# One third of a depthwise convolution moved from VectorE to four diagonal products on TensorE, with the four engines' plans written anew

## The chip, the cores and the metric

The kernel runs on one core of one Trainium2 chip. The metric is the device time of the whole kernel in microseconds (us): the median over runs of the kernel before against the median of the changed one. Engines are called as in the profile: PE is TensorE (PEld its weight loads), DVE is VectorE, ACT is ScalarE, POOL is GpSimd, SP is the engine that issues nearly all DMAs.

## The reference, cut to what matters

64 images go through a patch embedding (197 tokens of 192 channels), one Mamba block, a layer norm, one attention block with a routed low-rank addition, and a second layer norm. All is float32. The convolution that the change touches stands here:

```python
xz = x @ w_in.T
xs, z = jnp.split(xz, 2, axis=-1)                 # 384 channels each
xc = conv_general_dilated(xs.T, w_conv, padding=[(3, 0)], feature_group_count=384)   # 4 taps, depthwise, causal
xs = silu(xc.T)
proj = xs @ w_xproj.T                             # delta_raw, B (16), C (16)
delta = softplus(delta_raw @ w_dt.T + b_dt)
def step(h, inp):                                 # scan over the tokens, 384 channels x 16 states
    h = exp(dt * a) * h + dt * bt * xt
    y = sum_n(ct * h) + d_param * xt
y * silu(z) @ w_out.T
```

## The kernel before

Images are taken two at a time, as a pair (T = 394 tokens), so there are 32 pairs. The 384 inner channels are three chunks of 128. Every pair goes through five stages, and five pairs are under way at a time, each in another stage: e (embedding and the first chunk's input projection), f (the rest of the projections, convolution, silu, softplus), s (the scan), a (the attention block), z (the output projection and second norm). One turn of the loop moves every pair one stage on; it has 24 steps, and the order of each engine's work inside it is written out by hand.

The skeleton of a step n is the scan of stage s. ACT writes two decay factors into PSUM (`decay`, L642), POOL writes the input term (`term`, L556, DeltaX times B), DVE scans twice (`scan`, L877) and multiplies by C (`times_c`, L870), and PE adds four rows of states up by small products with `sumR` (`sums`, L1049, every second step, two steps behind; at the start of a chunk also a product with `diagD`, L1044). Around it stand the entries of the plans: `PE_PLAN`, `ACT_PLAN`, `DVE_PLAN`, `POOL_PLAN` map a step (on ACT a half step, on DVE a third) to words such as `f xz2`, stage and piece of work. The engines run their own lists in order and meet only at semaphores; a step number is a place in a list and no time.

The pieces that matter here:

- `xz0` to `xz5` are the input projections, two products each (L1076, L1077; `xz0` L1068, L1069). 0 to 2 are the convolution's input, 3 to 5 the gate z. They go through one PSUM bank, FB, that `patch0/1`, `bc` and `pv0` to `pv5` also use: the next one starts only when the one before has been copied out.
- For chunks 0 to 2 ACT copies twice out of FB: to `xpad` (L665, L649) and, times the last tap, to `cv` (`tap`, L668, L653). DVE then adds the three other taps (`conv0`, `conv1`, `conv2`, three SCALAR_TENSOR_TENSOR each, L898).
- `silu` on ACT loads a table, applies silu to all of `cv` (L681, gives `xs`) and to z (L683), and loads the other table back (L622). `bc` is the projection of `xs` (PE L1083, ACT copy L716), which goes to HBM and comes back as `rawb`, `Bb` and `Cb`; `abs`, `ep`, `square`, `series`, `small`, `lp`, `large`, `chosen`, `relu`, `dt`, `dtx` make the step size and its product with `xs` out of `rawb`.
- In stage a, `out0/1` (L1105 to L1107) is the Mamba block's output, `stats`, `dev` the norm, `h1T` its transpose (L1115), `gate` router logits and `down` (L1123 to L1128), `gate1`, `gate2` thirteen small DVE instructions that choose the experts, `wr` and `spread` (ACT L764, PE L1134) lay the weights out, `aw` (DVE L986) is their product. `q`, `k`, `v`, the scores `s0` to `s11` (L1162), their maxima (`max`, DVE L991), `t0` to `t11` (L1180), exponentials `e` (ACT L789), `pv` (L1190, copy L798) and the row sums `r` (L1198, L803, L805) follow. `z on` (POOL L562) divides; `proj0/1` (L1093), `res` (DVE L920) and `stats` (L926) are stage z.

## Time and profile before

| | |
|---|---|
| median of 3 runs | 3361.42 us (3356.67 to 3367.79) |
| profiled execution, own time | 3362.56 us |
| its span, first to last instruction | 3360.8 us |
| DVE busy | 3044.2 us, 91% of the span |
| PE busy | 2990.8 us, 89% |
| ACT busy | 2186.5 us, 65% |
| POOL busy | 1751.5 us, 52% |
| mean granted TensorE clock | 0.935 of full speed |

Busy times are the union of the recorded durations on an engine. Consecutive DVE instructions overlap by some 0.09 us in the records, so a sum of work is better taken from one start to the next. Each product of two float32 operands stands in the trace as two MATMUL rows. The lines behind L are those of the kernel before; the changed kernel's lie 5 to 26 higher.

### The profile page before, as it was taken

The numbers are of one execution on the slowest core, as the hardware profiler recorded it, in microseconds if no ns is written. First come the engines' busy times: TensorE is split into PE (matmuls) and PEld (weight loads), VectorE is DVE, ScalarE is ACT, GpSimd is POOL, SyncE is SP. The second block draws the span as 40 slices with busy tenths as digits, with TensorE's granted clock in tenths as the row PEclk, the third lists the DMA queues.
The fourth block names the chain that finished last, engine by engine and source line by source line (L and its number), as shares of the span: only waits on it lengthen the run. The fifth ranks groups of instructions, "written<-read, shape, count | busy, mean of one in ns | idle before, by whom it ended". The sixth has DMA issues, their size and how long they took to land.

```text
span 3360.8 us, 56669 instructions
## 1 busy us (share of the span) xinstructions
PE 2990.8 (89%) x19904; PEld 1769.7 (53%) x19904; DVE 3044.2 (91%) x4381; ACT 2186.5 (65%) x4145; POOL 1751.5 (52%) x996
## 2 busy tenths in 40 slices
PE   3489999999999999999999999999999999999887
PEld 1145555555555555555555555555555555555555
DVE  2889999999999999999999999999999999999872
ACT  2457666766666666766676776666677666676542
POOL 1545556554556555455655555655555565555530
PEclk8689999999999999999999999999999999999777
DMA  3434444334444333444433344442344443334400
GB/s 120 125 76 123 105 120 123 85 87 97 123 102 123 104 85 82 120 105 120 123 91 82 95 123 102 123 108 83 82 118 111 114 123 99 83 86 108 97 4 8
DMA packets 206963, 335.11 MB, mean 100 GB/s; under 512 B 35836, under 2 KB 185436, under 8 KB 202588
## 3 DMA queue, kind: packets, MB, share of 16 engines
q1 hardware_dynamic: 202928, 329.17, 38.7%
q8 instruction: 162, 2.65, 0.4%
q10 hardware_dynamic: 3756, 2.33, 0.2%
q14 instruction: 117, 0.96, 0.1%
HBM read 268.38 MB, written 62.99 MB: 99 GB/s over the span
## 4 chain that ended last, share of the span: by engine, by line
PE 40%; DVE 32%; ACT 16%; issue 10%; POOL 1%; DMA 1%; ACTq 0%; SPq 0%; DVEq 0%; POOLq 0%
DVE u L877 13%; DVE u L870 9%; DVE mpad L991 7%; PE PS L1180 6%; PE PS L1093 5%; PE PS L1190 4%; ACT region L789 4%; PE PS L1049 3%; ACT PS L642 2%; PE PS L1162 2%; PE PS L1198 2%; PE PS L1083 2%; ACT cv L696 2%; PE PS L1076 2%; ACT h L743 1%
## 5 line engine op out<-in xcount | busy, mean ns | idle before, releaser
L556 POOL TENSOR_TENSOR u<-dtxr,Bb 128x788 f32<-128x788 f32 x768 | 1327.7, 1731 | 1331.8 <-DVE u L870 736.3
L877 DVE TENSOR_TENSOR_SCAN u<-PS,u 128x394 f32<-128x394 f32 x1536 | 1454.2, 963 | 86.2 <-ACT PS L642 73.0
L642 ACT ACTIVATE PS<-dtr,negA 128x392 f32<-128x392 f32 x1536 | 901.1, 592 | 559.2 <-DVE u L877 546.5
L870 DVE TENSOR_TENSOR u<-u,Cb 128x788 f32<-128x788 f32 x768 | 796.7, 1037 | 2.1 <-DMA Cb<-scr 2.1
L789 ACT ACTIVATE region<-PS 99x788 f32<-99x788 f32 x384 | 311.5, 834 | 180.2 <-PE PS L1180 178.9
L1162 PE MATMUL PS<-kh,q 32*99 32x197 f32 x3072 | 345.5, 356 | 90.6 <-DVE mpad L991 43.5
L991 DVE TENSOR_REDUCE mpad<-PS 99x4 f32<-99x788 f32 x384 | 364.2, 963 | 27.9 <-PE PS L1162 25.1
L1162 PEld LDWEIGHTS PS<-kh,q 32*99 32x99 f32 x3072 | 228.8, 165 | 273.3 <-DVE mpad L991 141.6
L1049 PE MATMUL PS<-u,sumR 128*32 128x394 f32 x3072 | 343.7, 520 | 21.9 <-DVE u L870 20.5
L1180 PE MATMUL PS<-q,kh 32*99 32x197 f32 x3072 | 289.6, 382 | 8.7 <-ACT region L789 2.6
L1180 PEld LDWEIGHTS PS<-q,kh 32*99 32x99 f32 x3072 | 197.0, 179 | 118.2 <-ACT region L789 51.9
L1190 PE MATMUL PS<-region,va 99*32 99x197 f32 x3072 | 196.6, 380 | 51.9 <-ACT cv L653 34.3
L898 DVE SCALAR_TENSOR_TENSOR cv<-xpad,conv_sb,cv 128x394 f32<-128x394 f32 x288 | 202.3, 703 | 16.4 <-ACT cv L653 6.2
L1076 PE MATMUL PS<-hT,win_sb 128*128 128x394 f32 x320 | 146.4, 540 | 68.3 <-ACT cv L668 44.5
L1093 PE MATMUL PS<-wo_sb,o 128*99 128x192 f32 x768 | 168.3, 381 | 4.7 <-POOL o L562 4.7
L1093 PEld LDWEIGHTS PS<-wo_sb,o 128*99 128x99 f32 x768 | 153.1, 201 | 35.2 <-issue 20.2
L1151 PE MATMUL PS<-hcat,wqk_sb 128*128 128x394 f32 x384 | 170.0, 524 | 0.0
L1190 PEld LDWEIGHTS PS<-region,va 99*32 99x32 f32 x3072 | 88.4, 120 | 147.9 <-ACT o L798 47.6
L1049 PEld LDWEIGHTS PS<-u,sumR 128*32 128x32 f32 x3072 | 67.9, 110 | 186.6 <-issue 115.7
L1154 PE MATMUL PS<-aw,wqk_sb 128*128 128x394 f32 x384 | 160.1, 498 | 1.8 <-DVE aw L986 1.8
L1058 PE MATMUL PS<-region,wpatch_sb 128*128 128x392 f32 x384 | 140.2, 516 | 22.0 <-DMA region<-in_x_dram 22.0
L1152 PE MATMUL PS<-hcat,wqk_sb 65*128 65x394 f32 x384 | 159.7, 497 | 0.0
(133 smaller groups left out, 4350.9 us busy)
## 6 DMA issues: line engine op xcount, KB each, us to landing
dtr<-dts SPq DMA_DIRECT2D x384, 197.0 KB, 4.9
dtxr<-dxs SPq DMA_DIRECT2D x384, 197.0 KB, 5.1
region<-in_x_dram SPq DMA_DIRECT2D x32, 1176.0 KB, 5.3
Bb<-scr SPq DMA_DIRECT2D x512, 49.2 KB, 4.8
Cb<-scr SPq DMA_DIRECT2D x512, 49.2 KB, 4.5
dts<-dt SPq DMA_DIRECT2D x32, 591.0 KB, 3.0
dxs<-dtx SPq DMA_DIRECT2D x32, 591.0 KB, 3.8
hdump<-hT SPq DMA_DIRECT2D x32, 394.0 KB, 5.4
```

The costliest lines, as they stand in the source:

```text
L556: TT(u[k % NU][:], dtxr[:, g:g + 2, :], Bb[:, m:m + 1, :].to_broadcast([128, 2, T]), ALU.mult).then_inc(input_term, u_done.step(k))
L642: A(images(PS[:, EB + i, 0:T])[:, :, 1:], images(dtr[:, SR * c + h + i, :])[:, :, 1:], ACT.Exp, scale=negA[:, c, h + i, m:m + 1]).then_inc ...
L789: A(pT[k % 2][:, 2 * hp:2 * hp + 2].rearrange("p h k t -> p h (k t)"), PS[0:ROWS, AB + 2 * hp:AB + 2 * hp + 2, 0:T], ACT.Exp, scale=SCALE) ...
L870: TT(u[k % NU][:], u[k % NU][:], Cb[:, m:m + 1, :].to_broadcast([128, 2, T]), ALU.mult).then_inc(c_applied, hc_done.step(k))
L877: V.tensor_tensor_scan(u[k % NU][:, i, :], PS[:, EB + i, 0:T], u[k % NU][:, i, :], 0.0, ALU.mult, ALU.add).then_inc(scanned, h_done.step(( ...
L991: V.reduce_max(mpad[:, 2 * g:2 * g + 2, 128 * j:128 * j + 128].rearrange("p t (h d) -> p h t d", d=HSLOT)[:, 2 * hp:2 * hp + 2, :, HD], PS ...
L1049: last = MM(PS[SD * (h + i):SD * (h + i + 1), YB, 0:T], sumR[:], u[kk % NU][:, i, :], start=False, stop=(k % SPC == SPC - 1))
L1076: MM(PS[:, FB, 0:T], win_sb[:, 0, 128 * m:128 * m + 128], tok(0), start=True, stop=False)
L1093: last = MM(dst, o[:, j, cols(t)], wo_sb[:, j, :], start=(j == 0), stop=(j == HC - 1))
L1162: last = MM(PS[0:ROWS, AB + i, qt * LTOK:(qt + 1) * LTOK], q[rows, j, cols(2 * g + qt)], kh[rows, j, g * LTOK:(g + 1) * LTOK], start=True, ...
L1180: last = MM(PS[0:ROWS, AB + i, kt * LTOK:(kt + 1) * LTOK], kh[rows, j, cols(2 * g + kt)], q[rows, j, g * LTOK:(g + 1) * LTOK], start=True, ...
L1190: last = MM(PS[HSLOT * i:HSLOT * (i + 1), FB, 0:LTOK], va[:, 2 * g + kt, j * HPC + i, :], pT[k % 2][:, i, kt, :], start=(kt == 0), stop=(k ...
```

## The change

Chunk 2's convolution is done by PE. Setup builds four diagonal matrices `diagC` from `ident` and the four taps (four more DVE instructions of 128x128, once). Per pair, `cv2` is four products over shifted views of `xpad`, added up in FB and copied to `cv` by ACT. The scaled copy `tap2` and the three DVE instructions of `conv2` go. Besides, all four plans are written anew: nearly every piece of stages a, f, e and z has another step. The steps of the scan itself stay.

```diff
 PE_PLAN = {
-    1: ["f xz1", "a out0", "f xz2"], 2: ["a out1", "f xz3", "f xz4"], 3: ["a h1T", "a gate"],
+    0: ["f xz2"], 1: ["f xz1", "a out0", "a out1", "f cv2", "z proj0"], 2: ["f xz3", "z proj1"],
...
+        CPE = (2,)
+        diagC = sb("diagC", [128, len(CPE), NTAP, 128])
...
-            emptied_by[f"xz{m}"] = ("f_act", f"tap{m}" if m < DC else f"xz{m}")
+            emptied_by[f"xz{m}"] = ("f_act", f"tap{m}" if m < DC and m not in CPE else f"xz{m}")
+        for c in CPE:
+            emptied_by[f"cv{c}"] = ("f_act", f"cv{c}")
...
-                        if f.has(-1):
+                        if f.has(-1) and m in CPE:
+                            act.wait_ge(front_pe, f_pe.count(f.plus(-1), f"cv{m}"))
+                        elif f.has(-1):
                             act.wait_ge(front_dve, f_dve.count(f.plus(-1), f"conv{m}{NTAP - 2}"))
                         A(xpad[:, m, :, 3:], images(fbank), ACT.Copy).then_inc(front_act, f_act.step(what))
-                        if f.has(-1):
-                            act.wait_ge(front_pool, f_pool.count(f.plus(-1), "dt"))
-                        A(cv[:, m, :], fbank, ACT.Copy,
-                          scale=conv_sb[:, m, NTAP - 1:NTAP]).then_inc(front_act, f_act.step(f"tap{m}"))
+                        if m not in CPE:
+                            if f.has(-1):
+                                act.wait_ge(front_pool, f_pool.count(f.plus(-1), "dt"))
+                            A(cv[:, m, :], fbank, ACT.Copy,
+                              scale=conv_sb[:, m, NTAP - 1:NTAP]).then_inc(front_act, f_act.step(f"tap{m}"))
...
+                if what[:2] == "cv":
+                    c = int(what[2])
+                    act.wait_ge(front_pe, f_pe.count(f, what))
+                    if f.has(-1):
+                        act.wait_ge(front_pool, f_pool.count(f.plus(-1), "dt"))
+                    A(cv[:, c, :], fbank, ACT.Copy).then_inc(front_act, f_act.step(what))
                 if what == "silu":
...
-                    act.wait_ge(front_dve, f_dve.last(f, [f"conv{c}{NTAP - 2}" for c in range(1, DC)]))
+                    act.wait_ge(front_dve, f_dve.last(f, [f"conv{c}{NTAP - 2}" for c in range(1, DC) if c not in CPE]))
+                    act.wait_ge(front_act, f_act.last(f, [f"cv{c}" for c in CPE]))
...
+            for k, c in enumerate(CPE):
+                for j in range(NTAP):
+                    TS(diagC[:, k, j, :], id_sb[:], conv_sb[:, c, j:j + 1], None, ALU.mult)
...
+                elif what[:2] == "cv":
+                    c = int(what[2])
...
+                    pe.wait_ge(front_act, f_act.count(f, f"xz{c}"))
+                    for j in range(NTAP):
+                        last = MM(PS[:, FB, 0:T], diagC[:, CPE.index(c), j, :], xpad[:, c, :, j:j + LTOK], start=(j == 0),
+                                  stop=(j == NTAP - 1))
```

The order in which the instructions stand shows what the plans move. First PE, between the end of `out1` and `spread`. Before, `h1T` (L1115) and the eight short router products (L1123, L1124) stand next to each other, and behind them come `down`, `proj0` (L1093), `xz5` and `proj1`, and then `spread` (L1134); `bc` comes later. The rows are those from the last sums (L1049) ahead of `h1T`, and from the end of the router products on.

```order
L1049 MATMUL PS<-u,sumR 32x394 x4
L1115 MATMUL PS<-id_sb,h_1 128x99 x4
L1115 MATMUL PS<-id_sb,h_1 65x99 x4
L1123 MATMUL PS<-wgate_sb,hcat 99x8
L1124 MATMUL PS<-wgate_sb,hcat 99x8
...
L1128 MATMUL PS<-hcat,wdown_sb 128x394
L1093 MATMUL PS<-wo_sb,o 99x192 x6
L1076 MATMUL PS<-hT,win_sb 128x394
L1077 MATMUL PS<-hT,win_sb 128x394
L1093 MATMUL PS<-wo_sb,o 99x192 x6
L1049 MATMUL PS<-u,sumR 32x394 x4
L1134 MATMUL PS<-id_sb,region 128x99 x4
```

In the changed kernel `cv2` (L1102) comes behind `out1`, and `proj0`, `xz3`, `proj1` (L1119, L1094) follow at once. These rows are that piece.

```order
L1102 MATMUL PS<-xpad,diagC 128x394 x4
L1119 MATMUL PS<-wo_sb,o 99x192 x6
L1094 MATMUL PS<-hT,win_sb 128x394
L1095 MATMUL PS<-hT,win_sb 128x394
L1119 MATMUL PS<-wo_sb,o 99x192 x6
L1062 MATMUL PS<-xs,diagD 128x394
L1067 MATMUL PS<-u,sumR 32x394 x4
```

Further on in the same list `xz5` and a sum stand between `h1T` (L1141) and the router products (L1149), and `bc` (L1109) now stands ahead of `spread` (L1160).

```order
L1141 MATMUL PS<-id_sb,h_0 128x99 x4
L1141 MATMUL PS<-id_sb,h_0 65x99 x4
L1094 MATMUL PS<-hT,win_sb 128x394
L1095 MATMUL PS<-hT,win_sb 128x394
L1067 MATMUL PS<-u,sumR 32x394 x4
L1149 MATMUL PS<-wgate_sb,hcat 99x8
...
L1154 MATMUL PS<-hcat,wdown_sb 128x394
L1067 MATMUL PS<-u,sumR 32x394 x4
L1109 MATMUL PS<-xs,wbc_sb 33x394 x3
L1160 MATMUL PS<-id_sb,region 128x99 x4
```

So PE has two heavy pieces more between `out1` and `spread` (`cv2`, `bc`), one fewer (`xz2`, now ahead of the stretch), and the light pieces are apart. The second place is ACT around the silu, before: it stands behind `wr` (L764), and a decay (L642) stands right behind the second table load.

```order
L764 ACTIVATE region<-gk,gsum 99x128 x4
L642 ACTIVATE PS<-dtr,negA 128x2x196
L622 ACT_TABLE_LOAD
L681 ACTIVATE xs<-cv 128x1182
L683 ACTIVATE sz<-sz 128x1182
L622 ACT_TABLE_LOAD
L642 ACTIVATE PS<-dtr,negA 128x2x196
```

In the changed kernel the norm's small pieces of stage z (L736, L738), the copy of `xz5` (L682), the silu, and the router's exponential and `down` (L771, L773) stand in one run between two decays (L647), ahead of `wr` (L779).

```order
L647 ACTIVATE PS<-dtr,negA 128x2x196
L736 ACTIVATE rs<-mv,eps_sb 99x4
L738 ACTIVATE rs<-rs 99x4
L682 ACTIVATE sz<-PS 128x394
L627 ACT_TABLE_LOAD
L696 ACTIVATE xs<-cv 128x1182
L698 ACTIVATE sz<-sz 128x1182
L627 ACT_TABLE_LOAD
L771 ACTIVATE gk<-gk 99x32
L773 ACTIVATE hcat<-PS 128x394
L647 ACTIVATE PS<-dtr,negA 128x2x196
L779 ACTIVATE region<-gk,gsum 99x128 x4
```

The silu has moved from behind `wr` to ahead of the router's exponential, so `wr` and all behind it now also wait for the silu.

## Rows read from the trace of the kernel before

**Rows 1.** The page, part 1: busy time, share, instructions by engine.

```profile
PE 2990.8 (89%) x19904; PEld 1769.7 (53%) x19904; DVE 3044.2 (91%) x4381; ACT 2186.5 (65%) x4145; POOL 1751.5 (52%) x996
```

**Rows 2.** Timeline of DVE, `chosen` of pairs 2 and 31: start us, duration us.

```profile
247.77 1.52 DVE L909 COPY_PREDICATED dt<-ex,dtx 128x1182 f32<-128x1182 uint32 x1
...
3121.72 1.46 DVE L909 COPY_PREDICATED dt<-ex,dtx 128x1182 f32<-128x1182 uint32 x1
```

**Rows 3.** Windows, two turns: length; busy PE, PEld, DVE, ACT, POOL; clock.

```profile
1439.00:1537.80 98.80, 91.37 (x624) 54.60 (x622) 94.71 (x138) 68.05 (x129) 54.68 (x32) 0.97 0.41 105
1537.80:1634.94 97.14, 89.70 (x624) 53.09 (x622) 94.06 (x138) 68.05 (x129) 54.76 (x32) 0.98 0.43 107
```

**Rows 4.** Windows, behind the router products of the 98.80 turn.

```profile
1490.90:1494.30 3.40, 3.40 (x13) 3.07 (x12) 3.09 (x14) 1.37 (x3) 0.08 (x1) 0.50 0.02 5
```

**Rows 5.** Timeline: `proj0` and `aw` of the 98.80 turn; `proj0` of the 97.14 turn.

```profile
1490.78 3.79 PE L1093 MATMUL PS<-wo_sb,o 128*99 128x192 f32 x12
...
1499.74 0.57 DVE L986 TENSOR_TENSOR aw<-hcat,PS 128x394 f32<-128x394 f32 x1 [1.31 <-PE PS L1134]
...
1589.60 2.11 PE L1093 MATMUL PS<-wo_sb,o 128*99 128x192 f32 x12
```

**Rows 6.** Timeline of DVE: three instructions of a convolution, and what follows.

```profile
1583.37 1.96 DVE L898 SCALAR_TENSOR_TENSOR cv<-xpad,conv_sb,cv 128x394 f32<-128x394 f32 x3
1585.24 1.84 DVE L877 TENSOR_TENSOR_SCAN u<-PS,u 128x394 f32<-128x394 f32 x2
```

**Rows 7.** Timeline of PE: starts of `q0` and the next, three products apart.

```profile
1499.54 0.85 PE L1151 MATMUL PS<-hcat,wqk_sb 128*128 128x394 f32 x2
...
1501.56 0.82 PE L1151 MATMUL PS<-hcat,wqk_sb 128*128 128x394 f32 x2
```

**Rows 8.** Timeline of PE, the 97.14 turn: last sums of a pair, waits, `spread`.

```profile
1568.58 0.87 PE L1049 MATMUL PS<-u,sumR 128*32 128x394 f32 x8
...
1579.53 0.93 PE L1076 MATMUL PS<-hT,win_sb 128*128 128x394 f32 x2 [0.73 <-ACT cv L668]
...
1586.80 0.31 PE L1123 MATMUL PS<-wgate_sb,hcat 128*99 128x8 f32 x2 [0.78 <-ACT hcat L753]
...
1595.72 1.13 PE L1134 MATMUL PS<-id_sb,region 99*128 99x99 f32 x8
```

**Rows 9.** Timeline of DVE, the same turn: `gate2`, `aw`, norm statistics, one step.

```profile
1590.82 0.18 DVE L962 SCALAR_TENSOR_TENSOR gk<-gk,rev_sb 99x32 f32<-99x32 f32 x1
...
1592.94 0.18 DVE L978 TENSOR_REDUCE gsum<-gk 99x4 f32<-99x32 f32 x1
...
1596.90 0.56 DVE L986 TENSOR_TENSOR aw<-hcat,PS 128x394 f32<-128x394 f32 x1
...
1599.13 1.13 DVE L926 BATCH_NORM_STATS2 st<-region 99x6 f32<-99x192 f32 x4
...
1600.70 1.81 DVE L877 TENSOR_TENSOR_SCAN u<-PS,u 128x394 f32<-128x394 f32 x2
...
1603.30 0.97 DVE L877 TENSOR_TENSOR_SCAN u<-PS,u 128x394 f32<-128x394 f32 x1
```

**Rows 10.** Timeline of ACT: first table load of the silu, next decay.

```profile
1595.74 1.28 ACT L622 ACT_TABLE_LOAD   x1
...
1600.61 0.59 ACT L642 ACTIVATE PS<-dtr,negA 128x392 f32<-128x392 f32 x1
```

**Rows 11.** Timeline: POOL's `z on` and the DVE product beside it.

```profile
1570.38 2.70 POOL L562 TENSOR_TENSOR o<-o,hcat 128x1182 f32<-128x1182 f32 x1
...
1571.70 2.21 DVE L870 TENSOR_TENSOR u<-u,Cb 128x788 f32<-128x788 f32 x1
```

**Rows 12.** Timeline of ACT: `bc` copy, `abs`; DMA issues: `rawb`, us to landing.

```profile
1506.65 0.49 ACT L716 ACTIVATE bcs<-PS 33x394 f32<-33x394 f32 x1 [1.27 <-PE PS L1083]
...
1521.29 1.92 ACT L690 ACTIVATE ex<-rawb,bdt_sb,wdt_sb 128x394 f32<-128x394 f32 x3
...
rawb<-scr SPq DMA_DIRECT2D x32, 197.0 KB, 3.1
```

More of the change, by code:

```diff
@@ L103 @@
 PE_PLAN = {
[7 rows of a table removed]
[7 rows of a table added]
 }
 ACT_PLAN = {
[7 rows of a table removed]
[7 rows of a table added]
 }
 DVE_PLAN = {
[5 rows of a table removed]
[5 rows of a table added]
 }
 POOL_PLAN = {
-    0: ["z on"], 7: ["z shift"], 14: ["f series", "f small"], 16: ["f dt", "f dtx"],
+    0: ["z on"], 7: ["z shift"], 12: ["f series"], 13: ["f small"], 15: ["f dt", "f dtx"],
 }
@@ L275, in tower_kernel @@
                       {"silu": ["xs", "sz"], "abs": [f"abs{c}" for c in range(DC)],
-                       "xz1": ["xz1", "tap1"], "xz2": ["xz2", "tap2"],
+                       "xz1": ["xz1", "tap1"],
                        "relu": [f"relu{c}" for c in range(DC)]}.get(w, [w]))
@@ L343, in tower_kernel @@
         turn = {w: k for k, (_, w) in enumerate(uses)}
-        front_bank = [w for _, w in uses if w[:2] in ("pa", "xz", "bc", "pv")]
+        front_bank = [w for _, w in uses if w[:2] in ("pa", "xz", "bc", "cv", "pv")]
         wide = [f"{a}{k}" for a in "st" for k in range(len(halves))]
@@ L1077, in front @@
                     last = MM(PS[:, FB, 0:T], win_sb[:, 1, 128 * m:128 * m + 128], tok(1), start=False, stop=True)
+                elif what[:2] == "cv":
+                    c = int(what[2])
+                    if f.j is None and f.off == 0:
+                        pe.wait_ge(s_setup, 4)
+                    pe.wait_ge(front_act, f_act.count(f, f"xz{c}"))
+                    for j in range(NTAP):
+                        last = MM(PS[:, FB, 0:T], diagC[:, CPE.index(c), j, :], xpad[:, c, :, j:j + LTOK], start=(j == 0),
+                                  stop=(j == NTAP - 1))
                 else:
```

36 rows, old and new, of tables (ACT_PLAN, DVE_PLAN, PE_PLAN) are left out of this document.

## The prediction

> **What bounds it now.** I read the page first: DVE is busy 91% and PE 89% of the span, ACT and POOL far less [rows 1]. So two engines are nearly full, and a shift of work from the one to the other can help only if the other has room. Next I looked for the length of one turn of the 24 steps. The instruction `chosen` comes once a pair, so its starts measure it: 29 turns in 3121.72 - 247.77 = 2873.95 us, 99.10 us each [rows 2]. Everything else (the filling of the five stages ahead, the emptying behind) is some 490 us of the span and holds no steady turn.
>
> The turns are not alike. A window over a single one is 97.14 us long in one place and 98.80 in the neighbouring turn, with the same count of instructions [rows 3]. The reader is to see there that DVE's busy time differs by 0.65 us alone, 94.06 against 94.71, and the length by 1.66: in the longer turn DVE waits more. The place is behind the router products. In the 98.80 turn PE's granted clock is 0.50 from 1490.90 to 1494.30, which is the level of 1.2 GHz and not 2.4 [rows 4], right after a stretch in which PE ran `h1T`, waited and ran the eight short router products. The same `proj0` takes 3.79 us there and 2.11 in the other turn, and `aw` then waits 1.31 us for `spread` [rows 5]. So in most turns PE ends last in the stretch up to `spread`, and in the rest of the turn DVE hardly stops: the lengths are 97.14 for a clean turn and, over all, 1.96 more.
>
> In the clean turn DVE is busy 94.06 and PE 89.70 of 97.14 [rows 3]. They stand idle for 3.08 and 7.44 us. PE's idle time consists of short waits for a bank to be copied out (0.73 ahead of an `xz`, 0.78 ahead of the router products [rows 8]).
>
> **The change, part by part, for one turn.**
>
> DVE loses `conv2`. From its first instruction to the next one behind it are 1585.24 - 1583.37 = 1.87 us [rows 6]. DVE runs back to back there, so all of it comes off DVE's own time: 94.06 - 1.87 = 92.2 us.
>
> PE gains `cv2`. The trace has no product over a view of two runs of 197 columns with a gap between. The nearest row is a product of 128x128 by 394 columns: three of them from 1499.54 to 1501.56 are 2.02 us, 0.67 each [rows 7]. Four are 2.69. I take that, since the count of columns is the same; below, nothing (all of it in PE's idle time), above, all 2.69 on the path. PE's own time becomes 89.70 + 2.69 = 92.4, a little over DVE's. So neither engine can bring a turn under 92.4, and the room between the two has gone from 4.4 us to none.
>
> ACT swaps the scaled copy `tap2` for the copy of `cv2`, the same size: nothing. It holds because ACT has 29 us idle in a turn [rows 3]; without that cover it would be one copy of 0.49 [rows 12]. POOL and SP keep their instructions. The DMAs that a moved step issues: `bc` goes to HBM and comes back as `rawb` for `abs`. Before, 14.6 us lie between the copy and `abs`, and one transfer takes 3.1 to land [rows 12]. In the new plan the copy comes a step earlier and `abs` three steps earlier. Four scan steps of 2.60 (two scans and a product, 1600.70 to 1603.30 [rows 9]) are about 10 us against two transfers of 6.2: hidden. If it weren't, the decay behind `abs` would be late, and with it a scan.
>
> Setup has four more small DVE instructions. The trace's shortest DVE rows of this kind here are 0.18 us [rows 9], on many fewer elements, so 1 us once is my estimate, no more than the 1.87 that three whole convolution instructions take.
>
> The plans. The stretch that matters runs from the pair's last sums to `spread`: 1595.72 - 1568.58 = 27.14 us on PE in the clean turn [rows 8]. Into it come `cv2` (2.69) and `bc` (three products, 2.02), out of it goes `xz2` (two, 1.34): 30.5, if its waits stay. On DVE the same stretch ends with `aw`: 1596.90 - 1568.58 = 28.3. `aw` now stands one scan step later (+2.60), the statistics of stage z come ahead of it (1600.70 - 1599.13 = +1.57) and `conv2` is gone (-1.87): 30.6 [rows 6, 9]. The two lists are balanced in this stretch, to 0.1 us. That is what the new plan buys: `cv2` is put where DVE has as much to do. Behind it DVE has 97.14 - 28.3 - 2.60 - 1.57 = 64.7. Together 95.3, the old clean turn less 1.87.
>
> A new wait takes part of it back. ACT runs the silu with its two table loads in 4.87 us from the first load to the next decay [rows 10]. Before, `wr` stood ahead of it; now the silu stands ahead of the router's exponential, `down`, a decay and `wr`. Queued behind it are all of these: DVE waits for the exponential (third last instruction of `gate2`) and for the decay, PE for `wr` (`spread`), DVE again for `spread` (`aw`). What covers it on DVE is a scan step (2.60) and `gate2` up to its first use of the exponential, 1592.94 - 1590.82 = 2.1, together 4.7 [rows 9]. The run is 4.87 plus the copy of `xz5` at 0.49, so 0.6 stays open, and the decay behind adds its own 0.6 [rows 10, 12]: 1.2, of which I take 1.1. Bounds: nothing, and the whole 4.87. The clean turn becomes 95.3 + 1.1 = 96.4. As a check, that is 4.0 over the busier engine, where the old one stood 3.08 over; with both engines full it should be somewhat more.
>
> The clock. The old mean stood 1.96 over the clean turn, and most of it is the half clock behind the router products. In the new order `xz5` and a sum lie between `h1T` and those products, and a sum and `bc` behind `down`, so the light work no longer stands in one piece. On the other side PE may now wait about a microsecond ahead of `spread`, which is light too. I take half of the old surcharge, 1.0 (bounds: nothing, and 1.96 plus another drop of 1.66). So the mean turn becomes 97.4.
>
> The Trainium skill ("TensorE: Matmul & The Clock Gate", Part 1) says that the clock gate follows how busy the array has lately been and that the low level is the default. The trace agrees in its direction [rows 4]; no row tells whether the pieces moved apart are enough.
>
> **Sum.** 99.10 - 97.4 = 1.7 us a turn, times 32 pairs = 54, less 1 for setup: 53. Against the profiled execution's own 3362.56 that is 3309; that run lies 1.1 above the median of 3361.42, so the forecast is **3308 us**. Filling and emptying I leave as they are; there stages stand alone and `cv2` costs as much on PE as `conv2` on DVE, to 0.8 us.
>
> **The rivals.**
>
> *The half clock goes altogether.* Then the mean turn is the clean one, 96.4, or down to 95.3 if ACT's run is covered as well: 3361 - 32 x 2.7 = 3275, to 3240. For it: the router products are all that precedes the drop of rows 4. Against it: fuller engines have more places at which a slow stretch shows. 0.20.
>
> *PE becomes the bound and nothing is left.* If PE keeps 5.5 of its 7.44 us of short waits, the clean turn is 92.4 + 5.5 = 97.9, and with a surcharge of 1.2 it is 99.1 again. Time 3361, between 3345 and 3372. For it: these waits come from the one bank FB, which `cv2` now uses once more, and `xz3` can start only behind `cv2`'s copy on ACT. Against it: many of PE's waits are for DVE and shrink when DVE is the late one. 0.20.
>
> *POOL's large products fall on DVE's products.* This one ends slower. When POOL's `z on` ran from 1570.38 to 1573.08, DVE's product with C, started at 1571.70, took 2.21 us and ended 0.83 after POOL [rows 11]: it waited 1.38 and then ran. POOL has three more products over tensors of that size a turn (`small`, `dt`, `dtx`), and they stand at other steps now. One more full hit is 2.70, so the mean turn would be 100.1: 3361 + 32 x 1.0 = 3393, up to 3440 with two. It decides from 1.7 us of added waits a turn. Against it: the product with C is 0.9 of every 2.6 us of a step, so most hits are partial, and a late DVE is partly caught up where PE is the one waited for. 0.15.
>
> The Trainium skill ("SBUF — State Buffer", "SBUF: two separate sides") states this as an exclusive lock between GpSimd and a VectorE instruction with two SBUF inputs, held for the whole instruction; by that rule a hit costs what is left of POOL's instruction, which rows 11 bear out.
>
> **How the numbers follow.** The forecast case, mean turns of 96.7 to 98.1 and so 3285 to 3330 us, gets 0.45. With the rivals' 0.20, 0.20 and 0.15 all cases are in. The range leaves out the slower rival (0.15) and the last quarter of the first one (0.05): 3262 to 3372. What this measurement can tell from no change is 0.3%, 10 us: faster than 3351 are the forecast, the first rival and 0.08 of the second, 0.73; within it 0.11; slower 0.16.
>
> **What would show it.** In the profile after: DVE with 192 convolution instructions instead of 288, busy some 60 us less; PE with 256 more matmul rows of about 0.5 us recorded each and busy 3070 or so; `chosen` every 97.4 us; hardly any half clock right behind the router products; a wait of DVE for ACT about the end of `gate2`. The prediction is wrong if the turn is over 98.6 with DVE waiting for PE (second rival), if the product with C has a higher mean than before (third), or if `cv2`'s rows are much longer than 0.33 from start to start.

## The result and the profile after

The changed kernel takes 3347.74 us (median of five runs, 3341.93 to 3350.46) against 3365.92 for the one before (five runs), a ratio of 0.9949 with a 95% interval of 0.9931 to 0.9966. So it is faster, by 18 us, where 53 were forecast. The profiled execution took 3341.93 us, 20.6 less than the one of before; it is the fastest of the five, so a usual execution of the changed kernel is some 6 us longer than what its trace shows.

The page of the changed kernel, part 1, and three groups of part 5 (columns: count | busy us, mean ns | idle before, and what ended it):

```profile
PE 2959.8 (89%) x20160; PEld 1778.3 (53%) x20160; DVE 3013.3 (90%) x4289; ACT 2179.7 (65%) x4145; POOL 1791.7 (54%) x996
...
L888 DVE TENSOR_TENSOR u<-u,Cb 128x788 f32<-128x788 f32 x768 | 824.2, 1073 | 1.9 <-DMA Cb<-scr 1.9
...
L1009 DVE TENSOR_REDUCE mpad<-PS 99x4 f32<-99x788 f32 x384 | 361.6, 969 | 56.7 <-PE PS L1188 52.6
...
L916 DVE SCALAR_TENSOR_TENSOR cv<-xpad,conv_sb,cv 128x394 f32<-128x394 f32 x192 | 124.4, 648 | 21.6 <-ACT cv L658 14.2
```

Against [rows 1], DVE has 192 convolution instructions and is busy 31 us less, about half of the 60 expected. PE has 256 rows more, all of `cv2`, which cover 81 us in the steady turns, and yet it is busy 31 us less. The clock does not explain it: 25 of the 31 lie in the steady turns, which hold more half clock than before (further down). Rows of PE over the steady turns, the scores before and after:

```profile
L1162 PE MATMUL PS<-kh,q 32*99 32x197 f32 x2778 | 306.5, 347 | 80.2 <-DVE mpad L991 36.4 <-ACT va L771 24.3 <-ACT kh L775 17.1
```

```profile
L1188 PE MATMUL PS<-kh,q 32*99 32x197 f32 x2796 | 246.6, 347 | 65.9 <-DVE mpad L1009 65.9
```

The same products of the same mean length cover 60 us less, because more of them overlap in the records. So PE's busy time is not a fixed amount of work to which `cv2` could be added.

Now the turns. Timeline of DVE, `chosen` of pairs 2 and 31, and the window between them with the one of before under it (length; busy PE, PEld, DVE, ACT, POOL; clock):

```profile
241.94 1.44 DVE L927 COPY_PREDICATED dt<-ex,dtx 128x1182 f32<-128x1182 uint32 x1
...
3117.12 1.44 DVE L927 COPY_PREDICATED dt<-ex,dtx 128x1182 f32<-128x1182 uint32 x1
...
241.94:3117.12 2875.18, 2626.50 (x18258) 1586.19 (x18252) 2716.11 (x3858) 1967.10 (x3741) 1625.42 (x899) 0.96 0.41 104
```

```profile
247.77:3121.72 2873.95, 2651.60 (x18014) 1574.35 (x18013) 2741.83 (x3944) 1973.40 (x3741) 1587.46 (x900) 0.96 0.41 104
```

The steady turn has not become shorter: 2875.18 / 29 = 99.14 us against 99.10 [rows 2]. In these two executions the whole gain lies outside. The first of these `chosen` comes 5.8 us earlier, and what follows the last one is 239.1 us before (3360.8 - 3121.7) and 223.0 now. These two make 21.9, the turns give back 1.2, and the span is 20.7 shorter. Windows over the emptying, before and after:

```profile
3121.72:3360.80 239.08, 199.76 (x1342) 131.21 (x1340) 137.50 (x215) 101.96 (x208) 64.77 (x40) 0.76 0.16 39
```

```profile
3117.12:3340.10 222.98, 188.31 (x1336) 126.02 (x1332) 139.21 (x218) 101.52 (x207) 67.40 (x41) 0.82 0.17 41
```

The same work there ran at a clock of 0.82 where it was 0.76, and PE was busy 11.4 us less.

**Where the turn's 1.87 us went.** For every DVE instruction of 28 like turns I took the time from its start to the next one's start. The shortest of its kind I call its own work, the rest excess (a wait, or a longer run of the instruction itself). Own work went from 89.63 to 87.99 us a turn, 1.64 less: `conv2` is really gone. Excess went from 9.37 to 11.16, 1.79 more. In both sums the turn comes out (99.00, 99.15). The largest pieces of the excess by place, in us a turn:

| | before | after |
|---|---|---|
| product with C behind `z on` | 1.27 | 2.03 |
| `gate2` for ACT's exponential, and the scan behind it for a decay | about 0 | 1.07 |
| an instruction of `gate2` held by POOL's term | 0 | 0.53 |
| maxima behind the scores on PE | 0.2 | 1.42 |
| product into `q` behind the transposed maxima | 0.58 | 1.02 |
| first scan behind `bc` and `k0`, for ACT | 0.67 | 0.85 |
| `aw` and `res` behind `spread` and `proj` | 1.32 | about 0 |
| scan behind `yz2` | 1.04 | about 0.1 |
| `conv0` behind POOL | 0.65 | 0.15 |

Two groups of the steady stretch show the lines for the product with C and for the scores, the kernel before above and the changed one below:

```profile
L870 DVE TENSOR_TENSOR u<-u,Cb 128x788 f32<-128x788 f32 x696 | 720.7, 1036 | 0.0
L991 DVE TENSOR_REDUCE mpad<-PS 99x4 f32<-99x788 f32 x348 | 330.1, 962 | 2.9 <-PE PS L1162 0.2
```

```profile
L888 DVE TENSOR_TENSOR u<-u,Cb 128x788 f32<-128x788 f32 x696 | 747.2, 1074 | 0.0
L1009 DVE TENSOR_REDUCE mpad<-PS 99x4 f32<-99x788 f32 x348 | 327.4, 968 | 35.5 <-PE PS L1188 31.7
```

The 29 turns hold 26.5 us more of products with C (0.9 a turn) and 32.6 more of waits for scores (1.1 a turn).

Timeline of DVE in one turn (start, duration, in brackets the idle time before it and what ended it):

```profile
1043.20 0.57 DVE L1017 TENSOR_TENSOR q<-q,PS 128x394 f32<-128x394 f32 x1 [1.06 <-PE PS L1196]
...
1071.29 3.02 DVE L888 TENSOR_TENSOR u<-u,Cb 128x788 f32<-128x788 f32 x1
...
1098.66 0.98 DVE L895 TENSOR_TENSOR_SCAN u<-PS,u 128x394 f32<-128x394 f32 x1 [0.47 <-ACT PS L647]
...
1109.80 0.98 DVE L895 TENSOR_TENSOR_SCAN u<-PS,u 128x394 f32<-128x394 f32 x1 [0.80 <-ACT PS L647]
...
1122.27 2.98 DVE L1009 TENSOR_REDUCE mpad<-PS 99x4 f32<-99x788 f32 x3 [1.17 <-PE PS L1188]
```

POOL in the same turn: `z on` ran to 1073.47, and the product with C that started at 1071.29 took 3.02 us.

```profile
1070.78 2.69 POOL L567 TENSOR_TENSOR o<-o,hcat 128x1182 f32<-128x1182 f32 x1
```

PE: `cv2`, then `bc` of the same turn, then `spread` with its wait, and the first `q` rows:

```profile
1077.77 2.81 PE L1102 MATMUL PS<-xpad,diagC 128*128 128x394 f32 x8
1080.41 2.11 PE L1119 MATMUL PS<-wo_sb,o 128*99 128x192 f32 x12
...
1095.42 2.17 PE L1109 MATMUL PS<-xs,wbc_sb 128*33 128x394 f32 x6
...
1099.97 1.10 PE L1160 MATMUL PS<-id_sb,region 99*128 99x99 f32 x8 [2.38 <-ACT region L779]
1100.91 1.23 PE L1177 MATMUL PS<-hcat,wqk_sb 128*128 128x394 f32 x2
1101.93 1.52 PE L1178 MATMUL PS<-hcat,wqk_sb 65*128 65x394 f32 x2
```

`cv2` costs 2.64 us (1080.41 - 1077.77), and PE then waits 2.38 ahead of `spread` anyway. Two windows of this turn, behind the router products and behind `spread`:

```profile
1089.70:1093.10 3.40, 3.40 (x28) 1.95 (x27) 3.10 (x11) 2.71 (x8) 1.88 (x2) 1.00 0.01 2
1101.20:1104.60 3.40, 3.40 (x7) 1.72 (x6) 3.40 (x6) 2.06 (x4) 3.14 (x4) 0.51 0.35 63
```

The router's stretch, at 0.50 in [rows 4], is at full clock. The half clock now stands behind the wait for `spread` and its eight short products, over the first `q` and `k` products. Added up over the steady turns, the stretches at half clock (the 1.2 GHz level) are 7.6 us a turn before and 8.7 after: moved, not cut. By place, the router's 2.9 are gone, 3.1 stand behind `spread`, and the first 30 us behind `chosen`, where PE does the last scores, `v1` and the transposed maxima, hold 5.5 where they held 4.4.

### The profile page after: what moved, and what is told of

It reads as the page before. It is cut to its first block, busy times and chain, and to the rows that moved or that the text cites. A ratio compares the mean times of both kernels' runs of the same rounds, so it can differ in the third digit from the quotient of the medians.

```text
span 3340.1 us, 57183 instructions
## 1 busy us (share of the span) xinstructions
PE 2959.8 (89%) x20160; PEld 1778.3 (53%) x20160; DVE 3013.3 (90%) x4289; ACT 2179.7 (65%) x4145; POOL 1791.7 (54%) x996
## 4 chain that ended last, share of the span: by engine, by line
DVE 40%; PE 36%; issue 11%; ACT 11%; POOL 1%; DMA 1%; ACTq 0%; SPq 0%; DVEq 0%; POOLq 0%
DVE u L895 20%; DVE u L888 8%; DVE mpad L1009 5%; PE PS L1177 5%; PE PS L1178 4%; PE PS L1188 4%; PE PS L1180 4%; PE PS L1206 3%; ACT L627 2%; PE PS L1067 2%; PE PS L1167 2%; DVE cv L916 2%; PE PS L1169 2%; PE PS L1168 2%; PE PS L1196 1%
## 5 line engine op out<-in xcount | busy, mean ns | idle before, releaser
L647 ACT ACTIVATE PS<-dtr,negA 128x392 f32<-128x392 f32 x1536 | 895.1, 591 | 660.5 <-DVE u L895 650.7
L888 DVE TENSOR_TENSOR u<-u,Cb 128x788 f32<-128x788 f32 x768 | 824.2, 1073 | 1.9 <-DMA Cb<-scr 1.9
L1188 PE MATMUL PS<-kh,q 32*99 32x197 f32 x3072 | 280.7, 354 | 71.3 <-DVE mpad L1009 70.9
L1188 PEld LDWEIGHTS PS<-kh,q 32*99 32x99 f32 x3072 | 190.2, 164 | 209.5 <-DVE mpad L1009 118.1
L1206 PE MATMUL PS<-q,kh 32*99 32x197 f32 x3072 | 251.5, 361 | 5.9
L1216 PE MATMUL PS<-region,va 99*32 99x197 f32 x3072 | 178.6, 352 | 74.3 <-ACT o L813 37.1
L1206 PEld LDWEIGHTS PS<-q,kh 32*99 32x99 f32 x3072 | 170.7, 168 | 99.3 <-ACT region L804 49.4
L1178 PE MATMUL PS<-hcat,wqk_sb 65*128 65x394 f32 x384 | 178.1, 548 | 0.0
L1094 PE MATMUL PS<-hT,win_sb 128*128 128x394 f32 x320 | 145.0, 535 | 28.5 <-ACT xpad L672 18.1
L1131 PE MATMUL PS<-wout_sb,sz 128*99 128x192 f32 x768 | 148.4, 330 | 1.5 <-issue 1.5
L916 DVE SCALAR_TENSOR_TENSOR cv<-xpad,conv_sb,cv 128x394 f32<-128x394 f32 x192 | 124.4, 648 | 21.6 <-ACT cv L658 14.2
L1119 PE MATMUL PS<-wo_sb,o 128*99 128x192 f32 x768 | 137.2, 330 | 4.7 <-POOL o L567 4.7
```

What stands on the lines that cost most here:

```text
L647: A(images(PS[:, EB + i, 0:T])[:, :, 1:], images(dtr[:, SR * c + h + i, :])[:, :, 1:], ACT.Exp, scale=negA[:, c, h + i, m:m + 1]).then_inc ...
L888: TT(u[k % NU][:], u[k % NU][:], Cb[:, m:m + 1, :].to_broadcast([128, 2, T]), ALU.mult).then_inc(c_applied, hc_done.step(k))
L1178: MM(dst, wqk_sb[0:65, 1, w], h1T[1][0:65, :], start=False, stop=False)
L1188: last = MM(PS[0:ROWS, AB + i, qt * LTOK:(qt + 1) * LTOK], q[rows, j, cols(2 * g + qt)], kh[rows, j, g * LTOK:(g + 1) * LTOK], start=True, ...
L1206: last = MM(PS[0:ROWS, AB + i, kt * LTOK:(kt + 1) * LTOK], kh[rows, j, cols(2 * g + kt)], q[rows, j, g * LTOK:(g + 1) * LTOK], start=True, ...
```

## The experiments

Ratios are against the kernel before, run on the same chip, with 95% intervals; "turn" is the mean from one `chosen` to the next in the profile. On this scale the change itself is 0.9949 with a turn of 99.14. Differences in us against the change are between medians taken at different times, at which the kernel before had medians of 3354.8 to 3365.9; so they are good to some 10 us. A turn is that of one execution. Those of `no_on`, `late_fill2` and `late_onsplit` are the slowest of their four, those of `old_plan_cv2`, `one_tap`, `fill3` and of the change itself the fastest, so a difference between two turns is good to some 0.5 us.

### Which part does what

**old_plan_cv2**: `cv2` alone, in the plans of before.

```diff
+    1: ["f xz1", "a out0", "f xz2"], 2: ["a out1", "f cv2", "f xz3", "f xz4"], 3: ["a h1T", "a gate"],
...
+    0: ["f xz1"], 2.5: ["f xz2"], 3: ["f cv2", "f xz3"], 3.5: ["a dev"], 4: ["a h1T"], 5: ["a gate", "f xz4"],
```

> The convolution of chunk 2 goes to PE as in the changed kernel, but the four plans stay those of the kernel before, with cv2 put behind out1 and its copy ahead of that of xz3. Theory A (the products of cv2 are hidden in the changed kernel only because the new plan has room for them): here they fall into the stretch from the last sums to spread, in which PE already ended last, so a turn gets about 2.5 us longer, 101.6, and the kernel takes some 3440 us. Theory B (what is gained comes from the convolution alone and the plans add nothing): 3348 us, as the changed kernel.

Measured: 3470.03 us, 1.0312 (1.0283 to 1.0342), turn 102.34. In this place `cv2` is on the path and costs more than the 2.5 expected: 3.2 us a turn for 2.64 us of work.

**new_plan_conv2**: the new plans, with `conv2` back on DVE.

```diff
-    0.6: ["a yz2"], 2.6: ["a stats0"], 3.6: ["a stats1"], 4.3: ["f conv1"], 5.3: ["z res"], 6: ["z stats"],
+    0.6: ["a yz2"], 2.6: ["a stats0"], 3.6: ["a stats1"], 4.3: ["f conv2", "f conv1"], 5.3: ["z res"], 6: ["z stats"],
```

> The new plans, but chunk 2's convolution back on DVE (tap2 on ACT, conv2 ahead of conv1 in step 4). Theory A (DVE and then ACT's silu run set the end of the stretch up to spread, PE comes early there): DVE's 1.87 us come back in full, a turn of 101.0, some 3408 us. Theory B (PE is the bound of the new turn): PE is 2.7 us a turn lighter, so the turn does not grow and the time is 3348 us or down to 3300.

Measured: 3444.42 us, 1.0263 (1.0227 to 1.0299), turn 102.48: worse than I had it. So each half alone makes the kernel slower and the two together faster, each tried at one place in the plans. Given the new plans, the move is worth 97 us, 3.3 a turn. 1.64 of it is the work. Some 1.5 more is a convolution instruction that sits behind POOL's input term (2.03 us for one of 0.63); another step for `conv2` could avoid that and was not tried. Half clock is 12.4 us a turn here, 3.8 more than in the change. The emptying takes 223.2 us as in the change, and what lies outside the 29 turns is 18.3 us shorter than before, of the change's 21.9. With `cv2` in the old plans it is 1.4 shorter. So most of that gain goes with the plans.

**one_tap**: `cv2` with one of its four products; three taps of chunk 2's convolution are left out.

```diff
-                    for j in range(NTAP):
+                    for j in range(NTAP - 1, NTAP):
...
```

> The changed kernel with three of the four products of cv2 left out (only the last tap is computed, so the convolution of chunk 2 is incomplete). Theory A (cv2 is hidden, PE waits 2.4 us for wr ahead of spread anyway): no change, 3348 us within 8. Theory B (PE bound): the 2.0 us of PE time come off the turn, 3284 us.

Measured: 3419.57 us, 1.0173 (1.0146 to 1.0200), turn 101.70. Both theories missed it. Taking 2 us of products away made the kernel 72 us slower. Windows of one turn and of its half clock, then PE, POOL and DVE of that turn:

```profile
1148.00:1250.40 102.40, 90.88 (x632) 53.92 (x628) 95.10 (x135) 68.07 (x129) 54.75 (x31) 0.93 0.40 101
1214.00:1220.80 6.80, 6.34 (x15) 4.23 (x16) 6.19 (x9) 5.09 (x13) 3.81 (x4) 0.50 0.21 39
```

```profile
1214.46 2.00 PE L1160 MATMUL PS<-id_sb,region 99*128 99x99 f32 x8 [2.53 <-ACT region L779]
1216.25 1.57 PE L1177 MATMUL PS<-hcat,wqk_sb 128*128 128x394 f32 x2
```

```profile
1200.26 1.71 POOL L561 TENSOR_TENSOR u<-dtxr,Bb 128x788 f32<-128x788 f32 x1 [5.30 <-PE PS L1067]
...
1200.31 2.50 DVE L888 TENSOR_TENSOR u<-u,Cb 128x788 f32<-128x788 f32 x1
```

The half clock lasts 6.8 us here, and `spread` itself falls into it (2.00 us for 1.10). PE does less work than in the change and the turn is longer, so the amount of PE's work isn't the bound. And POOL's input term, released by PE's sums, now starts 0.05 us ahead of DVE's product, which takes 2.50 us instead of 0.95.

### POOL's `z on`

**no_on**: `z on` over two columns alone; the division by the row sums is left out.

```diff
+                    TT(o[:, 0, 0:2], o[:, 0, 0:2], rinv[:, 0, 0:2], ALU.mult).then_inc(end_pool, z_pool.step("on"))
```

> The changed kernel with POOL's product z on over two columns instead of 1182 (nearly all of the division by the row sums is left out). Theory A (the wait of the product with C behind z on, 2.03 us a turn, is on the path): a turn of 97.1, 3283 us. Theory C (DVE's wait there is made good later, because something else ends last before spread): less than 0.5 us a turn, over 3332 us.

Measured: 3311.25 us, 0.9853 (0.9833 to 0.9872), turn 98.45. The wait of the product with C is gone, 2.03 us, and the turn is 0.69 shorter. The medians are 36 us apart, 1.1 a turn. So between half and two thirds came back as other waits.

**on3**: `z on` in three pieces, one behind the other.

```diff
+                    for j in range(HC):
+                        last = TT(o[:, j, :], o[:, j, :], rinv[:, j, :], ALU.mult)
...
```

> The changed kernel with z on cut into three products of 394 columns, so that the product with C can come in between. If the wait of 2.03 us is one instruction of POOL holding off another of DVE until it ends, a cut leaves at most one third of it, 0.9 us: a turn shorter by about 1 us, 3316 us. If POOL's three pieces follow each other without letting DVE in: 3348 us.

Measured: 3352.95 us, 0.9980 (0.9966 to 0.9994), turn 99.52. The wait falls from 2.03 to 0.85, and the next step's is 1.29. Small pieces spread the hit and don't remove it.

### The wait behind the silu run, and half clock

**dev_late**: `z dev` behind `wr` and `bc` on ACT.

```diff
-    5.5: ["z dev", "f xz5", "f silu", "a gate"], 6: ["a wr"], 6.5: ["f bc"], 8: ["z fin"], 9: ["a k1", "a k0"],
+    5.5: ["f xz5", "f silu", "a gate"], 6: ["a wr"], 6.5: ["f bc", "z dev"], 8: ["z fin"], 9: ["a k1", "a k0"],
```

> The changed kernel with z dev on ACT behind wr and bc instead of ahead of the silu, so that the silu starts when xz5 is there. Theory A (DVE waits for the exponential and the decay behind the silu run, 1.5 us a turn): the run starts about 1 us earlier, a turn loses 0.7 to 1.1 us, 3318 us. Theory C (something else is as late): under 0.3 us a turn, 3340 us or more.

Measured: 3313.69 us, 0.9865 (0.9849 to 0.9881), turn 97.99, 34 us below the change. The waits behind the silu run (the last 1.07 of them) are gone, so they were a real cost of that order. The 0.53 behind POOL's term in `gate2` stays.

**fill3**: three needless products into `spread`'s bank, in PE's wait ahead of it.

```diff
+                    for _ in range(3):
+                        MM(PS[:, bank("spread"), 0:T], wdown_sb[:, 0, :], h1T[0], start=True, stop=True)
```

> The changed kernel with three needless products of 128x394 ahead of PE's wait for wr (into spread's own bank, which spread then overwrites). PE waits 2.4 us there, so they cost it nothing. Theory D (the half clock behind that wait makes q and k late, with them the scores, and DVE waits 0.8 us for a decay behind k0 and 1.2 for the scores): the half clock behind spread goes, a turn loses 1.5 to 2 us, 3290 us. Theory A without the clock (the silu run alone sets it): no change, 3348 us.

Measured: 3316.07 us, 0.9873 (0.9842 to 0.9905), turn 98.07. Work that nobody needs makes the kernel 32 us faster. The waits behind `k0` and for the scores fall from 0.85 to 0.08 and from 1.19 to 0.51. But in some turns a half clock stretch of up to 13.7 us now stands 2.9 us behind `chosen`, and there are new waits of 0.7.

**max_first**: the scores ahead of `patch1` on PE, `max11` ahead of `chosen` on DVE.

```diff
+    13: ["a s5", "a s6"], 14: ["e patch0", "a s9", "a s8"], 15: ["a s11", "a s10", "e patch1", "a s7"],
...
+    15.3: ["e hT0", "a max9", "a max8"], 15.6: ["a max11", "f chosen"], 16: ["a max10"],
```

> The changed kernel with patch1 behind s11 and s10 on PE and max11 ahead of chosen on DVE, so that PE has work while s7 waits for its banks. Theory D (PE's wait of 1.8 us ahead of s7 brings the half clock in which v1 runs, and DVE then waits 1.0 us for the transposed maxima): a turn loses 0.8 us or more, 3322 us. If the half clock there has another cause: under 0.3 us a turn.

Measured: 3354.06 us, 0.9985 (0.9968 to 1.0002), turn 99.73: no gain. But the edit did two things. The wait for the transposed maxima, 1.02 us, is gone, and half clock fell to 7.9 us a turn. In exchange one instruction fewer stands between `chosen` and the next product with C, which now meets POOL's `dt` and takes 1.00 us longer:

```profile
1243.38 1.94 DVE L888 TENSOR_TENSOR u<-u,Cb 128x788 f32<-128x788 f32 x1
```

```profile
1241.80 2.68 POOL L589 TENSOR_TENSOR dt<-dt,cv 128x1182 f32<-128x1182 f32 x1 [3.61 <-DVE dt L927]
```

So this run doesn't tell what the late maxima cost.

**late_fill2**, **late_fill3**: `dev_late` with two or three of the needless products ahead of `spread`.

> The changed kernel with both edits that helped: z dev behind wr and bc, and two needless products of 128x394 ahead of spread (PE's wait there is shorter now). If the silu run and the half clock behind it are two costs, both go: 3285 us. If each edit took away the same wait, it stays at 3314 us.

> As late_fill2 with three needless products. With z dev moved PE waits about 1.5 us ahead of spread and three products take 2.0: if the clock needs the third, it is faster than with two by up to 0.5 us a turn; if PE has become late for spread, slower by 0.5 us a turn, 3300 us.

Measured: 3318.08 us, 0.9894 (0.9867 to 0.9920), turn 98.61; and 3327.53 us, 0.9904 (0.9878 to 0.9930), turn 99.07. The two gains don't add. The half clock is 9.9 and 10.5 us a turn, most of it from some 3 us behind `chosen` on: there PE has waited 1.8 us for a maximum that frees the banks of `s7`, and then runs `v1` and the transposes of the maxima. DVE's wait for these is 1.6 us, where the change has 1.0.

**one_tap_fill**, **conv2_fill**: six needless products ahead of `spread` in `one_tap` (three taps left out) and in `new_plan_conv2`.

> The kernel with one product of cv2 instead of four (three taps left out), and six needless products ahead of spread: PE's work is that of the changed kernel with three needless ones, only elsewhere. If what made the version with one product slow was PE's clock alone, it takes what that kernel takes, 3316 us. If it was also POOL's input term, which starts earlier and then holds off the product with C (1.5 us a turn in the trace of the version with one product), 3364 us.

> The new plans with chunk 2's convolution on DVE, and six needless products ahead of spread: PE's load is the same as with cv2 and three needless ones, and what differs is DVE's work of 1.87 us a turn. If the move itself is worth just that, 3316 + 60 = 3376 us. If the move was worth the whole 97 us between the changed kernel and this one without needless products, 3413 us.

Measured: 3421.82 us, 1.0175 (1.0135 to 1.0216), turn 101.69; and 3447.47 us, 1.0268 (1.0246 to 1.0289), turn 102.50. No help in either: the product with C behind POOL's term stays in the first (1.49 us), and the half clock is still 8.4 and 10.5 us a turn. Six products are also too many. They take 4.0 us at 0.67 each, PE's wait ahead of `spread` was 2.5 in both kernels, and DVE now waits 1.3 us for `spread` (`aw`), where it waited for nothing in `new_plan_conv2` and 0.6 in `one_tap`. So neither run shows what a filled wait alone gives; three products were not tried here.

**fillm**, **fill_both**, **late_fillm**: three needless products with weights of zero, added into the sums' bank YB, in the place of the maxima (ahead of `s7`); alone, with `fill3`, and with `dev_late`.

```diff
+                    if what == "s7" and a.plus(1).exists:
+                        for _ in range(3):
+                            MM(PS[:, YB, 0:T], zero_sb[:], xs[a.plus(1).parity][:, 1, :], start=False, stop=False)
```

> The changed kernel with three needless products (zero weights, added to the bank of the sums, which leaves it as it is) where PE waits 1.8 us for the banks of s7. If that wait brings the half clock in which v1, the transposes and the products t run, it goes and DVE's wait of 1.0 us behind hT1 with it: 3315 us. If the half clock comes from the transposes and the small products themselves: 3348 us or a little more.

> Needless products in both of PE's waits, ahead of spread and ahead of s7. If the two half clock stretches are independent costs, both go: a turn of 97.0, 3280 us. If the one comes back as the other shrinks: 3316 us as with the first alone.

> z dev late and the needless products ahead of s7. If the silu run and the wait ahead of s7 are separate costs: 3314 less 30, 3285 us. If not: 3314 us.

Measured: `fillm` 3362.59 us, 0.9998 (0.9985 to 1.0011), turn 99.80; `fill_both` 3268.80 us, 0.9714 (0.9700 to 0.9729), turn 96.61; `late_fillm` 3272.30 us, 0.9729 (0.9713 to 0.9746), turn 96.82. Windows of `fill_both`: one turn, and the place behind `spread`; then `spread` and its neighbours on PE.

```profile
1209.50:1305.40 95.90, 91.46 (x652) 54.53 (x648) 93.31 (x135) 67.74 (x129) 56.22 (x31) 1.00 0.42 108
1270.50:1273.90 3.40, 3.28 (x16) 2.01 (x15) 2.93 (x6) 3.33 (x9) 0.61 (x1) 1.00 0.00 0
```

```profile
1270.14 2.25 PE L1161 MATMUL PS<-hcat,wdown_sb 128*128 128x394 f32 x6
1272.51 1.14 PE L1164 MATMUL PS<-id_sb,region 99*128 99x99 f32 x8
1273.48 0.85 PE L1181 MATMUL PS<-hcat,wqk_sb 128*128 128x394 f32 x2
```

A whole turn at full clock is 95.9 us long. The first `q` rows take 0.85 where they took 1.23. Half clock is 2.15 us a turn, against 8.7. Filling the place of the maxima alone gives +15 us, that of `spread` alone -32, both -79. With `fill3` the 3.1 us behind `spread` go, and the first 30 us behind `chosen` hold 6.2 for 5.5. With `fillm` the half clock there moves some 10 us on, and behind `spread` it grows to 4.8. So what the one place gives up, the other takes in part, until both are filled. DVE's waits say the same. In `fill_both` three have fallen, by 2.56 us together: the transposed maxima (1.02 to 0), the first scan behind `k0` (0.85 to 0) and the scores (1.19 to 0.51). The turn is 2.53 shorter. In `fillm` the first is gone too, but the scan behind `k0` waits 1.46 and two scans behind `chosen` wait 1.2 for decays, for 0.4. `late_fillm` fills one place only, and there the earlier silu cuts PE's wait ahead of `spread` from 2.3 to 1.6: half clock 5.75. The Trainium skill ("TensorE: Matmul & The Clock Gate", Part 1) has the gate follow how busy the array has lately been. `fill_both` agrees with it; `fillm` as a whole doesn't, since with more work on PE it has more half clock, 10.2 us a turn.

**late_onsplit**: `dev_late`, with two thirds of `z on` at POOL's step 0 and a third at step 1.

```diff
-    0: ["z on"], 7: ["z shift"], 12: ["f series"], 13: ["f small"], 15: ["f dt", "f dtx"],
+    0: ["z part"], 1: ["z on"], 7: ["z shift"], 12: ["f series"], 13: ["f small"], 15: ["f dt", "f dtx"],
...
```

> z dev late as before, and z on in two pieces, two thirds behind the first input term of a turn and one third behind the second. DVE's wait behind the first piece is 0.9 us shorter, and 0.9 come in the next step if the third piece meets the product there. If the pieces only move the wait: 3314 us as with z dev late alone. If the second piece meets a product only in part: 3300 us.

Measured: 3331.80 us, 0.9903 (0.9874 to 0.9931), turn 98.96: 18 us worse than `dev_late` (13 by the ratios). The wait behind `z on` did fall, from 2.1 to 1.25 and 0.25, but DVE waits 1.8 us for the transposed maxima (0.8 in `dev_late`) and 1.9 for a sum behind them, and half clock rose from 7.9 to 10.5.

**late_both**: `dev_late`, two needless products ahead of `spread` and three ahead of `s7`. **conv2_both**: `new_plan_conv2` with six and three.

> The changed kernel with z dev late, two needless products ahead of spread and three ahead of s7. Against needless products in both waits (3269) the silu run starts earlier: if DVE's waits behind it are then still on the path, 3245 us. If the turn is bound elsewhere by now: 3269 us.

> The new plans with chunk 2's convolution on DVE, six needless products ahead of spread and three ahead of s7. Against the same with cv2 (3269): if the move is worth DVE's 1.87 us a turn and no more, 3329 us. If it also saves the 1.5 us that a convolution instruction waits behind POOL's input term in this plan, 3375 us or more.

Measured: `late_both` **3238.06 us**, 0.9636 (0.9617 to 0.9656), turn 95.87: the fastest version, 110 us below the change and 125 below the kernel before. `conv2_both` 3448.40 us, 1.0264 (1.0241 to 1.0287), turn 102.66. In `conv2_both` POOL's term and the convolution instructions start together, and three that span 1.96 on their own [rows 6] span 3.41:

```profile
1223.24 1.85 POOL L557 TENSOR_TENSOR u<-dtxr,Bb 128x788 f32<-128x788 f32 x1 [3.40 <-PE PS L1051]
```

```profile
1223.44 3.41 DVE L900 SCALAR_TENSOR_TENSOR cv<-xpad,conv_sb,cv 128x394 f32<-128x394 f32 x3
```

Its clock is still 0.93 as a mean, half clock 10.7 us a turn. And as in `conv2_fill` the six products make `spread` late for DVE's `aw`, by 1.5 us a turn:

```profile
1243.68 0.57 DVE L988 TENSOR_TENSOR aw<-hcat,PS 128x394 f32<-128x394 f32 x1 [1.10 <-PE PS L1138]
```

So what the move alone is worth with the clock held up was not measured. In `late_both` ACT's exponential and the scan behind `gate2` meet without a wait:

```profile
1164.12 0.23 ACT L772 ACTIVATE gk<-gk 99x32 f32<-99x32 f32 x1
```

```profile
1165.04 0.18 DVE L998 TENSOR_REDUCE gsum<-gk 99x4 f32<-99x32 f32 x1
...
1165.36 0.96 DVE L897 TENSOR_TENSOR_SCAN u<-PS,u 128x394 f32<-128x394 f32 x1
```

## Why the prediction was right in sign and too large

**Right.** DVE's loss of work: 1.87 forecast, 1.64 measured. The waits of `aw` and `res` behind the router's slow stretch: the clock term took 1.0 off, and 1.3 went. `cv2`'s price on PE: 2.69 forecast, 2.64 measured, eight rows of 0.33 as [rows 7] gave, the gap in the view costing nothing. That it is hidden: PE waits 2.38 us for `wr` behind it. The new wait behind the silu run, at the place named (the exponential in `gate2`, the decay behind it, `wr`, `spread`): 1.1 forecast, 1.07 measured, 0.51 for the exponential and 0.56 for the decay.

**The clock term failed.** "I take half of the old surcharge" should have brought the half clock down. The step it rested on was right, since the router's stretch is at full clock. But the very sentence that I weighed against it, that PE "may now wait about a microsecond ahead of `spread`, which is light too", was the bigger half: the wait is 2.38 us, and the half clock behind it takes as much as the old one. The total went from 7.6 to 8.7 us a turn. I priced a place and should have priced every light stretch of the turn, the maxima among them. `fill_both` shows what these stretches cost: 99.14 - 96.61 = 2.5 us a turn, in three waits of DVE.

**"Behind it DVE has 64.7" failed too.** I took the second two thirds of the turn as unchanged but for its own work. Its waits grew: scores by 1.2, transposed maxima by 0.4, `z on` by 0.8, the scan behind `k0` by 0.2; and in the stretch before, 0.5 in `gate2` behind POOL's term. None of them is a term of the sum. Against them stand old waits that went (`spread` 1.3, `yz2` 0.9, `conv0` 0.5), of which only `spread` was counted. So the turn lost 1.6 of work and 2.8 of waits, and gained 4.2 of waits and the rest in small pieces. With both engines near full, a wait removed at one place appears in part at the next: `no_on` removed 2.03 and the turn became 0.7 to 1.1 shorter.

**"PE's own time becomes 89.70 + 2.69" failed as a reading.** PE is busy 90.6 us a turn with `cv2` and was 91.4 without, so 92.4 was no lower bound, and the page has 2959.8 where 3070 was forecast. Busy time on PE holds slack between overlapping products.

**"Filling and emptying I leave as they are" failed**, and for the good: 21.9 us, all of the measured gain. The new plans empty the pipeline in 223 us for 239, with or without `cv2`; each figure is one execution, and over all versions with the new plans it runs from 216 to 229. I had read the 490 us outside the steady turns as fixed, and they follow the plans as well. That the forecast had the sign right is therefore luck: the gain it named, in the steady turn, did not come.

**The rivals.** *The half clock goes altogether*: its price was right (96.4 forecast, 96.61 in `fill_both`), its condition did not come about by itself. *PE becomes the bound*: the turn came out as it said, and by the test that I had set (over 98.6, DVE waiting for PE) it is the nearest. Its mechanism is refuted: less work on PE made the kernel slower (`one_tap`), more made it faster (`fill3`, `fill_both`). What binds is when the results of PE and ACT come. *POOL's products on DVE's*: partly so. The mean of the product with C rose from 1037 to 1073 ns, 0.9 us a turn, under the 1.7 from which I had it decide; with 0.5 in `gate2` and 0.5 less at `conv0` the sum of such hits changed by 0.8. (Two full hits would by that rival's own sum give 3479, not 3440.) The Trainium skill ("SBUF — State Buffer", "SBUF: two separate sides") has an exclusive lock for an instruction's whole length; the 3.02 us product that ended 0.84 behind `z on` agrees.

**Open.** Why half clock moves from the one place to the other, so that filling the place of the maxima gives nothing alone and 47 us on top of `fill3`. Why no kernel has a turn between 99.8 and 101.7, with fourteen below and six above. And what the move of `conv2` is worth at full clock.

## What to carry to other kernels

Where two engines are both 90% busy, price a move by when the others get their results, and check every light stretch of PE, not only the one that runs slow now. Where a trace shows half clock behind waits of PE, try needless products in the waits, as many as the wait holds and at all light places at once: here 32 us were gained at one place, none at the other, and 79 at both, while six products in a wait for less than four made DVE wait. When an edit gains nothing, look whether it brought two instructions of POOL and DVE together. And read filling and emptying as part of what new plans change.

## What the runs showed of the hardware

- Needless products in PE's waits made a kernel with PE 89% busy faster, by 79 us in `fill_both`, and taking three real products of `cv2` away made it 72 us slower (there the clock is only one of two causes seen; the other is a product with C behind POOL's term).
- Half clock stretches move rather than go: 6.3 to 12.4 us a turn in every version but three, `late_fillm` (5.75), `late_both` (3.4) and `fill_both` (2.15). `conv2_both` has both places filled and keeps 10.7.
- A POOL product of two SBUF tensors holds off small DVE instructions too. POOL's term ran from 1093.86 to 1095.60; the `gate2` instruction with two SBUF inputs of 99x32 took 0.72 us and ended 0.04 behind it, while the one ahead, with an input in PSUM, took 0.19 beside the same term.

```profile
1093.86 1.74 POOL L561 TENSOR_TENSOR u<-dtxr,Bb 128x788 f32<-128x788 f32 x1 [2.28 <-DVE u L888]
```

```profile
1094.69 0.19 DVE L974 TENSOR_TENSOR gk<-PS,gs 99x32 f32<-99x32 f32 x1
1094.92 0.72 DVE L980 SCALAR_TENSOR_TENSOR gk<-gk,rev_sb 99x32 f32<-99x32 f32 x1
```
